# Output stores of a binary-convolution and wavelet kernel: from SyncE's queue to one that ScalarE issues

**Trace summary.** How to read it: one execution, slowest core, us unless ns; L and a number is a source line. 1 busy time by engine, 2 the same in 40 slices (tenths; PEclk the granted TensorE clock), 3 DMA queues, 4 the chain that set the end, 5 groups by cost and what they waited for, 6 DMA issues and landing times. The chain is left out here.

```text
span 519.5 us, 10972 instructions
## 1 busy us (share of the span) xinstructions
PE 406.7 (78%) x4544; PEld 210.6 (41%) x4544; DVE 440.8 (85%) x426; ACT 316.4 (61%) x374; POOL 141.0 (27%) x46
## 2 busy tenths in 40 slices
PE   0327588999888988889897979798989898968540
PEld 0113244545454444535453535354544444435310
DVE  0615658799999999999999999979999999898863
ACT  3342548595858676767777776659485766362430
POOL 5000000003223232323232314032332323234335
PEclk9978799999999999999999999998999999896765
DMA  8888798989798999999999989898989978522254
GB/s 220 211 154 184 127 226 149 224 154 205 171 225 215 221 225 208 237 194 238 205 224 206 233 189 250 175 234 195 225 207 222 205 155 175 118 79 52 72 126 124
DMA packets 26834, 96.89 MB, mean 186 GB/s; under 512 B 8616, under 2 KB 9008, under 8 KB 26784
## 3 DMA queue, kind: packets, MB, share of 16 engines
q1 hardware_dynamic: 26784, 96.18, 82.3%
HBM read 27.82 MB, written 25.69 MB: 103 GB/s over the span
## 5 line engine op out<-in xcount | busy, mean ns | idle before, releaser
L435 POOL TENSOR_TENSOR res<-res,xin 128x1568 f32<-128x1568 f32 x32 | 133.4, 4167 | 372.6 <-DVE res L873 372.6
L1025 PE MATMUL cv<-planes,wl 64*64 64x385 f16 (+3 forms) x2304 | 183.2, 345 | 53.0 <-DMA planes<-pkbuf 29.9
L1025 PEld LDWEIGHTS cv<-planes,wl 64*64 64x64 f16 (+1 forms) x2304 | 89.8, 109 | 147.0 <-issue 76.0
L478 ACT ACTIVATE qb<-cv 128x784 f16<-128x784 f32 x96 | 78.8, 821 | 95.8 <-PE cv L1025 95.5
L799 DVE SCALAR_TENSOR_TENSOR xin<-cv,scale,xin 128x784 f32<-128x784 f32 x96 | 97.8, 1028 | 36.8 <-PE cv L1045 36.8
L810 DVE SCALAR_TENSOR_TENSOR xin<-qb,bscale,xin 128x1568 f32<-128x1568 f16 x48 | 89.5, 1864 | 1.3 <-ACT qb L478 0.8
L873 DVE SCALAR_TENSOR_TENSOR res<-half,obias 128x784 f32<-128x784 f32 x64 | 73.5, 1158 | 0.3
L859 DVE TENSOR_TENSOR half<-band 128x784 f32<-128x784 f32 x64 | 67.5, 1061 | 3.8 <-ACT band L488 3.8
L488 ACT ACTIVATE band<-lb,bias,inv 128x784 f32<-128x784 f32 x64 | 62.4, 998 | 6.0 <-PE lb L1158 5.8
L525 ACT ACTIVATE neg<-xin,nkbias 128x1568 f32<-128x1568 f32 x32 | 51.3, 1602 | 22.0 <-DVE xin L821 12.3
L821 DVE SCALAR_TENSOR_TENSOR xin<-neg,calpha,xin 128x1568 f32<-128x1568 f32 x32 | 58.9, 1842 | 5.3 <-ACT neg L525 5.2
(11 more groups left out here) (83 smaller groups left out, 296.9 us busy)
## 6 DMA issues: line engine op xcount, KB each, us to landing
out<-res SPq DMA_DIRECT2D x64, 392.0 KB, 4.8
xin<-in_x SPq DMA_DIRECT2D x30, 784.0 KB, 9.9
planes<-pkbuf SPq DMA_DIRECT2D x64, 217.0 KB, 8.7
planes<-planes SPq DMA_DIRECT2D x32, 434.0 KB, 4.1
planes<-pkbuf SPq DMA_DIRECT2D x128, 54.1 KB, 7.5
planes<-planes SPq DMA_DIRECT2D x32, 106.6 KB, 2.9
planes<-planes SPq DMA_DIRECT2D x32, 102.7 KB, 2.8
xin<-in_x SPq DMA_DIRECT2D x4, 392.0 KB, 6.0
```

The costliest lines, as they stand in the source:

```text
L435: nc.gpsimd.tensor_tensor(res[:, im, :], res[:, im, :], xin[:, l % SLOTS, im, :], ALU.add) \
L478: nc.scalar.activation(qb[:, 2 * j:2 * j + 2, :], cv[:, t:t + 2, 0:TN], ACT.Copy, scale=STEP / PACK).then_inc(s_q, 1)
L1025: return nc.tensor.matmul(cv[f * C:(f + 1) * C, t, 0:TN].rearrange("p (r w) -> p r w", w=W)[:, :, a:b], wl[rows, v, k, :], pl[rows, row:ro ...
```

**Timings so far.**

| what | value |
|---|---|
| time, median of 3 runs | 523.87 us (520.96 to 528.75) |
| time of the profiled execution | 521.31 us |
| its span in the profile | 519.5 us |
| VectorE busy | 440.8 us (85%) |
| TensorE busy | 406.7 us (78%) |
| ScalarE busy | 316.4 us (61%) |
| GpSimd busy | 141.0 us (27%) |
| DMA queue of SyncE, share of 16 engines | 82.3% |
| stores | 64 transfers of 392.0 KB, median 4.8 us from issue to landing |
| SyncE waiting for GpSimd ahead of stores | 61.0 us in 11 waits |

**Reference program.**

```python
# block 0: three 3x3 convolutions of a signed input, two of them of shifted planes
out  = sign(x + bias0)
s    = conv3x3(out, bw(w0)) + conv3x3(shift4(out, 1), bw(w1)) + conv3x3(shift4(out, 3), bw(w2))
x    = prelu(batch_norm(s) + x + bias1) + bias2        # bw(w) = mean|w| * sign(w)
# block 1: Haar wavelet, fusion, spatial and channel attention, projection, inverse Haar
fused       = relu(bn1(conv1x1(concat(haar_dwt(x)), fusion_w)))
spatial_out = sigmoid(conv7x7([mean_c(fused), max_c(fused)])) * fused
ch_map      = sigmoid(mlp(mean_hw(spatial_out)) + mlp(max_hw(spatial_out)))
projected   = relu(bn2(conv1x1(ch_map * spatial_out, proj_w)))
out         = haar_idwt(split(projected, 4)) + x
```

**Change tried.** ScalarE issues the stores of pairs 0 to 12, at fixed places in its own stream: for the first image of a pair after the channel map of the pair behind it, for the second after the last band of the next pair. SyncE keeps the stores of pairs 13 to 15. Each store becomes one transfer of 128 partitions where it was two of 64, so the counts on the store semaphores halve.

```diff
                 if pair >= SLOTS:
                     for im in range(2):
-                        sp.wait_ge(s_st[im], 32 * (pair - SLOTS) + 32)
+                        sp.wait_ge(s_st[im], 16 * (pair - SLOTS) + 16)
...
                 im = ORDER[i]
                 sp.wait_ge(s_out[im], pair + 1)
-                for f in range(2):
-                    sp.dma_start(ov[f][:, 2 * pair + im:2 * pair + im + 1, :],
-                                 res[f * C:(f + 1) * C, im:im + 1, :]).then_inc(s_st[im], 16)
+                sp.dma_start(ov[:, :, 2 * pair + im, :], res[:, im, :]).then_inc(s_st[im], 16)
...
             for p in range(4, PAIRS - 2):
                 base_plane(p)
                 column_shifts(p, 1)
-                store(p - 4, 0)
                 column_shifts(p, 2)
                 row_shifts(p, 1)
-                store(p - 4, 1)
                 row_shifts(p, 2)
                 upper(p, 1)
                 upper(p, 2)
...
         @block.scalar
         def _(act):
+            def store(pair, i):
+
+                if not live(pair):
+                    return
+                im = ORDER[i]
+                act.wait_ge(s_out[im], pair + 1)
+                act.dma_start(ov[:, :, 2 * pair + im, :], res[:, im, :]).then_inc(s_st[im], 16)
+
...
                 bands(p - 2, 2)
                 quotients(p + 1, 0)
                 bands(p - 2, 3)
+                store(p - 3, 1)
                 spatial_map(p - 1)
                 negative(p, 1)
                 quotients(p + 1, 1)
...
                 hidden(p - 1)
                 channel_map(p - 1)
+                store(p - 2, 0)
                 quotients(p + 1, 4)
...
                 if dx == 0 and l:
-                    dve.wait_ge(s_st[im], 32 * l)
+                    dve.wait_ge(s_st[im], 16 * l)
```

More of the change, by code:

```diff
@@ L379, in _ @@
             column_shifts(PAIRS - 2, 1)
-            store(PAIRS - 6, 0)
             column_shifts(PAIRS - 2, 2)
             row_shifts(PAIRS - 2, 1)
-            store(PAIRS - 6, 1)
             row_shifts(PAIRS - 2, 2)
@@ L388, in _ @@
             column_shifts(PAIRS - 1, 1)
-            store(PAIRS - 5, 0)
             column_shifts(PAIRS - 1, 2)
             row_shifts(PAIRS - 1, 1)
-            store(PAIRS - 5, 1)
             row_shifts(PAIRS - 1, 2)
@@ L395, in _ @@
             upper(PAIRS - 1, 2)
-            store(PAIRS - 4, 0)
-            store(PAIRS - 4, 1)
             store(PAIRS - 3, 0)
@@ L404, in _ @@
             for im in range(2):
-                sp.wait_ge(s_st[im], 32 * PAIRS)
+                sp.wait_ge(s_st[im], 16 * PAIRS)
         @block.gpsimd
@@ L642, in _ @@
             bands(PAIRS - 4, 3)
+            store(PAIRS - 5, 1)
             spatial_map(PAIRS - 3)
@@ L651, in _ @@
             channel_map(PAIRS - 3)
+            store(PAIRS - 4, 0)
             quotients(PAIRS - 1, 4)
@@ L659, in _ @@
             bands(PAIRS - 3, 3)
+            store(PAIRS - 4, 1)
             spatial_map(PAIRS - 2)
```

**After the run.** Run time went up by 53.9%.

The changed kernel took 804.6 us (median of 4 runs, 803.4 to 805.5) against 525.8 us before (its median over 4 runs now): the ratio is 1.539, with a 95% interval of 1.532 to 1.545. The profiled span went from 519.5 to 801.9 us. Beside the experiments the kernel before was run again, with a median of 522.5 us over 15 runs, and the ratios further on are taken to its fast runs, which leaves out one of 767.1 us.

A forecast was written before the change was run, and what follows sets the result against it. The prediction took VectorE to bound the kernel from 105 to 465 us, with DMA engines also close to full. It summed 523.9 minus 3.4 us to about 520.5 us, with a range of 512 to 528 us.

The forecast's parts named there:

- The bytes stored stay the same: Stores to memory, over the whole kernel: the amount written does not change; no term in us was given for it.
- The rival named: Main loop: stores between plane copies double TensorE's 1.38 us wait in some 11 pairs, adding 15.2 us; slower by over 2%: 0.09.
- The tail: Last three pairs, at the kernel's end: their stores stay on SyncE; no term in us was given.
- The gain of 3.4 us from a freer SyncE: Main loop, 105 to 490 us: a quarter of VectorE's 13.5 us waiting for TensorE's corrected convolution comes back, about 3.4 us.
- TensorE's wait for the upper planes: In a pair: upper planes leave some 1.2 us sooner without SyncE's 1.23 us store issue; TensorE's 1.38 us wait nearly closes.
- ScalarE's stall: ScalarE's first store of a pair: reached at 258.90 us, tile ready at 258.81 us, so ScalarE hardly stalls.

**Why the prediction was wrong.**

The prediction was 520.5 us, within 512 to 528 us; measured were 804.6 us.

**The main cause.** Each store became one transfer whose memory side counts 2 x 64 x 1568, and its data went through two of the sixteen DMA engines. The packets of ScalarE's queue show it: 130 per store (128 rows and 2), where a store of half an image had 80 (64 rows and 16). So do the last 100 us, in which little but stores is left, at a DMA share of 0.12 (2 of 16 is 0.125). One store followed another every 15.1 us there, at 53 GB/s; before, each half landed in a median of 4.8 us. The form alone, put into the kernel before with every store still on SyncE, took 825.1 us. Everything else of the change with the halves put back took 521.2 us. One transfer per image of the same size with 128 rows outermost on the memory side, in the new queue, took 516.5 us and had 144 packets per store (128 rows and 16); its rows land in another order, so it is a test and no kernel to use.

The Trainium skill, page "DMA: Bandwidth & Descriptors", section "Why a DMA increments its semaphore by 16 and not by 1", says that a transfer runs on the largest number of engines, at most 16, that divides the slowest dimension of size over 1 of both its access patterns. The traces agree: slowest counts of 2, 64 and 128 on the memory side, beside 128, 64 and 128 partitions, gave 2, 16 and 16 extra packets.

**The step that failed: "The bytes stored stay the same".** That is true, 25.69 MB were written before and after, and it was used as if it said that the stores cost the same. The sum had terms for who issues a store and when, and none for the form of the transfer, although the diff shows two transfers of 64 partitions turn into one whose memory side begins with the two halves of an image. The term left out was worth 282.4 us of span, as putting the halves back alone took all of the loss away.

**The rival named: plane copies that land later because stores run between them, 539 us.** The place was right and the cause and the size were not. Planes did land late: TensorE waited 203.3 us for base planes (the unshifted plane, which starts the convolution of a pair), after 29.9 us before. The last base-plane copy of a pair took 17.1 to 18.1 us from issue to landing in ten pairs of the main loop, after 9.6 to 11.8 us before. With the halves in the same queue and at the same places it took 8.7 to 12.4 us, TensorE's wait for base planes was 39.8 us, and nothing was lost, ratio 0.996 (0.991 to 1.001). So it is the slow stores that hold a plane copy up, and not the second queue. That the copy waits for its share on the two engines is likely, but no row shows on which engine a copy waited.

**How stores of 15 us made a pair 21 us longer.** A pair took 26.7 us before, and two stores of 15.1 us already need 30.2. On top of that came the order on SyncE: a load waits for the stores of an earlier pair, and the base plane of the next pair is issued behind that load. This closed a ring: store, load, base plane, convolution, band (a stage of ScalarE that stands ahead of the store in its stream), next store. One turn took 47.9 us. With the loads moved behind the next pair's first plane copies, the slow stores kept, the kernel took 749.5 us (one run) at 42.1 us a pair: SyncE's waiting ahead of the loads is worth about 55 us. VectorE then waited 191.4 us for stores, in place of 91.6 us, and why a store took 21.1 us in that loop, where stores by themselves took 15.1, stays open.

**The tail, which was to stay as it was because the last three pairs stay on SyncE.** Their six stores changed form too; 56.7 us of the loss lie behind GpSimd's last add of the pairs that ScalarE stores.

**The gain of 3.4 us from a freer SyncE.** With the halves put back, VectorE's wait for the corrected convolution between 105 and 490 us was 9.8 us, after 13.5 us: 3.7 us less. But the reason given, that TensorE's wait for the upper planes (the last copies of the shifted planes) would nearly close, did not hold: its matmuls waited 20.7 us for copies among the planes, 11 times, after 20.4 us in 11. So the size came near by luck. All of VectorE's waiting in that stretch was 15.6 us after 17.6 us. And the ratio of 0.996 has 1 inside its interval; no gain is shown for the queue alone. The Trainium skill, page "DMA: Bandwidth & Descriptors", section "Issuing engines are not separate DMA queues", says that transfers of all issuing engines run on the same 16 DMA engines, and that a second issuer saves only issue time. The 0.996 agrees with that.

**ScalarE's stall.** Hardly any was expected, and hardly any came: in the changed kernel, for 22 of its 26 stores GpSimd's add had ended 0.9 to 17.7 us before ScalarE issued the store, and for the other four 0.3 us or less. In one pair it was 2.7 us for the first image (346.45 and 349.13 us) and 17.7 us for the second (362.09 and 379.81 us), so ScalarE came to the second store long after its tile was ready. A store's issue took 0.53 us in most cases.

**What to carry to other kernels.**

Before two transfers are merged into one, read the outermost count of both sides: 128 partitions on the on-chip side did not help while the memory side began with 2. The check is cheap in a trace: packets of the queue over the number of transfers, less the rows, gave the number of engines, and a stretch with nothing but stores, at a DMA share near 2/16, said the same. When a store slows, look for what waits for it in order, because here a load that stood ahead of other copies on one issuing engine passed its wait on to them.

**What the runs showed of the hardware.**

Two engines moved the stores' rows of 6,272 bytes at 53 GB/s, while the main loop before ran at up to 219 GB/s with the sixteen engines 0.95 busy. Splitting the transfer by pixels, which halves the size and doubles the number of transfers, left them on two engines (130 packets each, 782.8 us).

TensorE's busy time rose from 406.7 to 440.2 us with the same 4,544 matmuls. Eight matmuls of the projection took 0.83 us at 350.47 us, and 1.51 us at 378.21 us, shortly after an idle time of 17.44 us. The mean granted clock from 105 to 490 us was 0.78, where the kernel before, in which TensorE seldom idled, showed 0.96. Of the two levels, 2.4 and 1.2 GHz, the lower one was granted for part of each turn. It came behind the waits, and it went away with them: with the halves put back the clock in that stretch was 0.98. The lower clock lies on the ring: the first 24 matmuls of a pair took 3.30 us behind that idle time, and 1.83 us in the kernel before.

```profile
267.48 1.83 PE L1025 MATMUL cv<-planes,wl 128*64 128x392 f16 x24 [0.53 <-DMA planes<-pkbuf]
```
